# Macaron block on eight cores: a three-hop norm, held-back clearing, stage-wise priorities, and Silu in the last FFN run

## Chip, cores and metric

The kernel runs on all 8 cores of one Trainium2 chip. The 16 sequences are shared out, two to a core, and all weights go to every core; the cores don't talk to each other. The metric is the device time of the slowest core in microseconds. Before the change it is 180.85 us (median of 3 runs, 180.69 to 181.17).

## What is computed

Each sequence (256 tokens, 128 channels, float32) goes through half a step of a mixture-of-experts FFN, a differential attention, and half a step of the same FFN again:

```python
x = x + 0.5 * ffn(layernorm(x))
x = x + attn(layernorm(x))
x = x + 0.5 * ffn(layernorm(x))

# layernorm: (x - mean) / sqrt(var + 1e-5)
# ffn: scores = softmax(x @ gate_w) over 8 experts; the best two are kept and renormalised
#      y = sum_e w[:, e] * ((silu(x @ w_gate[e]) * (x @ w_up[e])) @ w_down[e])   (256 hidden)
#      and a ninth, shared expert of weight 1
# attn: 16 query heads and 4 key heads of 8 channels; q and k get an RMS norm, a rotary turn with
#      a radius, q a gain; each head is cut in halves (q1, k1, v1), (q2, k2, v2), each causal:
#      y = concat(a1 - lp * a2, a1 + lp * a2) @ Wo.T
```

## The kernel before

A core holds its two sequences (b = 0, 1) in `x_sb` as two tiles of 128 tokens each. There are four FFN runs of nine experts (f = 0 to 3: sequences 0 and 1 ahead of attention, then 0 and 1 after it) and two attentions. A norm has the number l = 0 to 5: 0 and 1 ahead of FFN runs 0 and 1, 2 and 3 ahead of the attentions, 4 and 5 ahead of FFN runs 2 and 3.

**Norm.** `stats` and `moments` on VectorE give mean and variance, `lifted` (L878, L879) the negated mean and the variance plus epsilon, `power` on GpSimd the power -0.5 (L642) and its product with the negated mean (L643), `normed` on ScalarE the normalised tile `xn` (L717, two activations). TensorE transposes it (`turn_x`, L1196), ScalarE and VectorE split it into a high and a low part of 'fp32r' (`x_hi`, L723, and `x_lo`, L883).

**Products.** A float32 product is three matmuls in fp32r: high with high, low with high, high with low (helper lines L1188 to L1190). The weights are split as well, as they arrive: `split_hi` on ScalarE (L700), `split_lo` on VectorE (L847), one expert at a time.

**FFN.** Per expert c: `gate_proj` and `up_proj` (12 matmuls of 256 columns), an activation on ScalarE, `hidden` on VectorE (L989), which multiplies by the up part, for all but the shared expert `weigh` on VectorE (L998), which multiplies by the routing weights, and `down_proj` (L1257, 4 matmuls in the trace). `hid` has three buffers, so a down projection must be done before the third next `hidden`. In runs 0 and 1 the activation is Silu (L746); in runs 2 and 3 (`TANH_RUNS`) it is Tanh (L744), and `silu_mul` on VectorE (L980) makes Silu of it, since Tanh shares a table of ScalarE with Exp and run 2 overlaps the second attention. Routing is a chain of some twenty small VectorE steps from `gate_max` (L888) to `weights_lo` (L973), then a transposition, and `spread` (L1225), which lays each expert's weights out over all partitions with the help of the constant `pick`.

**Attention.** After `project`: `mean_sq`, `guess` (a first value of 1/sqrt by an integer shift, L1021, and a subtraction from a magic number, L1023) and nine `newton` steps on VectorE, `rotate` on GpSimd, `scale_heads`, then `stack_hi` and `stack` for each half (L1060 to L1063, L1072, L1073), which place queries and keys, high and low, side by side in `qs` and `ks`. These must have been cleared by GpSimd (`clear_q`, L597; `clear_v`; `clear_k`, L610). Then come transpositions, scores, row maxima (L1092), the transposed scores (`mix`), Exp (L794), causal clearing on GpSimd (L684) and the product with the values.

**Start.** GpSimd makes the identity, clears `qs`, `ks` and `v1`, and makes `before`, `rank_bar` and `pick` (`make_ranks`, L576 to L584). TensorE runs 10 dummy matmuls (`warm_up`, L1184) and 5 more after the first transposition. SyncE issues all loads: `x` of sequence 0, the small constants, experts 0 and 1, `x` of sequence 1, the other experts, the attention weights.

**Order.** Nothing is ordered by hand. `plan()` is a list scheduler that runs when the kernel is built. It knows the steps, what each waits for, a cost for each (`PARTS`), earliest times for loads and clears (`LOADED`, `CLEARED`), and picks for each engine, among the steps ready soonest, the one with the longest path to the end plus a preference (`PREFER` by name, `AHEAD` by stage, six stages: run 0, run 1, attention 0, attention 1, run 2, run 3). Each engine then executes its list in exactly that order, with semaphore waits; an instruction that waits holds up all behind it on its engine.

Of the kernel before, what the change touches and what calls it, by code (L numbers as in the profile page):

```python
# [65 lines left out]
PREFER = {
    "add_att": 4.8, "add_y": 5.5, "all_odds": -1.7, "balance": -0.8, "below_one": 104, "best_two": 1.1,
    "causal": 8, "choose": -0.1, "clear_k": -21.7, "clear_q": -8.8, "clear_v": -31.1, "combine": -5.7,
    "compare": 1.3, "count": 5, "denominators": -11.5, "down_proj": -125.7, "exp": 7.7, "gate_max": 6.4,
    "gate_proj": -96.4, "gate_tanh": -1.2, "gated_v": -21.7, "guess": -34.8, "hidden": -42.8, "inverse": -16.4,  # L70
    "invert_two": 5.5, "keep_o": -0.4, "keep_qkv": -19.8, "keep_spread": 0.2, "keep_w": -8.3, "less_max": -50.1,
    "lifted": -0.8, "load_table": -6.5, "logits": 0.6, "lower": -0.4, "make_gain": -13.2, "make_ident": 19.4,
    "make_lambda": 20.1, "make_mask": -1.4, "make_ranks": 59.7, "make_rotary": 23.4, "mean_sq": 2.6, "mix": -4,
    "moments": 0.3, "newton": 1.8, "normalise": -23.7, "normed": -73.4, "odds": -0.7, "out_proj": 5.2,
    "place_k": -10.8, "place_q": 11.6, "place_q2": -0.4, "power": 6.8, "project": 0.2, "raise_two": 29.5,
    "rotate": 2, "row_max": -15.7, "scale_heads": 8.9, "score_max": -51.3, "scores": -5.1, "shift": -6.5,
    "shift_hi": -36.3, "silu": 14, "silu_mul": -42, "split_att_hi": 24.1, "split_att_lo": 4.4, "split_gate_hi":
    17, "split_gate_lo": 0.2, "split_hi": 9.7, "split_lo": -64.8, "spread": 5.3, "stack": 6, "stack_hi": -93,
    "stats": -2.3, "sum_two": 13.7, "times_lambda": 13.7, "turn_k": 2.4, "turn_o": -63.6, "turn_q": -155.5,
    "turn_q2": 0.1, "turn_w": 18.7, "turn_x": 8, "turn_y": 2.7, "turn_ya": 26.7, "up_proj": 3.9, "values": -1.1,  # L80
    "warm_up": 0.8, "weigh_v": -184.7, "weights": 2.5, "weights_hi": -29, "weights_lo": 26, "x_hi": 1.1, "x_lo":
    -7.5, "y_out": -4.9, "ya_hi": 16.5, "ya_lo": 2.5,
# [43 lines left out]

# [1297 lines left out]
```

## Time and profile before

| | |
|---|---|
| device time, median of 3 runs | 180.85 us |
| the profiled execution: its own time | 180.73 us |
| its span on the slowest core (176.8 to 179.0 us over the cores) | 179.0 us |
| TensorE matmul busy | 164.5 us (92%) |
| VectorE busy | 135.8 us (76%) |
| ScalarE busy | 94.3 us (53%) |
| GpSimd busy | 53.3 us (30%) |

The span runs from the first to the last instruction; about 1.7 us lie around it. L numbers are lines of the kernel. Matmuls are pipelined: the distance between the starts of two is what one costs, while the durations shown overlap, so that a TensorE busy to 92% still has slack. The page cuts the span into 40 slices and gives the busy share of each in tenths:

```profile
PE   6429999999999988989998999999999999999992
DVE  0464879864568996999996999866768989887870
ACT  3246456213942219578789667769845251362210
POOL 7979200000249202086450605725500100000000
```

TensorE (PE) has a gap in the second and third slice, 4.5 to 13.4 us, and small ones near the 16th. VectorE (DVE) is fullest between 67 and 110 us. GpSimd (POOL) has its work at the start and in the attentions.

### The profile page before, as it was taken

Reading aid. Unit: us, or ns where it says so; the run is one execution under the profiler, and the core shown is the slowest. Engines: PE = TensorE matmul, PEld = TensorE weight load, DVE = VectorE, ACT = ScalarE, POOL = GpSimd, SP = SyncE. Lnnn points to the kernel's source line nnn. Section 1 sums busy time; section 2 is a strip of 40 time slices with the busy share of each in tenths; the row PEclk is TensorE's granted clock in tenths of the full one; section 3 lists DMA queues with packets and bytes.
Section 4 is the critical chain, followed back from the end, with each engine's and each line's share of the span. In section 5 each row is a group of like instructions: output and inputs, shape, how many; then the busy total and the mean of one; then the engine's idle time right before and its main releaser. Section 6 shows DMA issues by size and latency. Waiting matters only on the chain.

```text
span 179.0 us, 3368 instructions; the slowest of 8 cores (176.8 to 179.0 us)
## 1 busy us (share of the span) xinstructions
PE 164.5 (92%) x1079; PEld 131.0 (73%) x1079; DVE 135.8 (76%) x427; ACT 94.3 (53%) x192; POOL 53.3 (30%) x123
## 2 busy tenths in 40 slices
PE   6429999999999988989998999999999999999992
PEld 5129898998999965445664577568768998999981
DVE  0464879864568996999996999866768989887870
ACT  3246456213942219578789667769845251362210
POOL 7979200000249202086450605725500100000000
PEclk9999999999999999999999999999999999999998
DMA  4996000000000000000000000000000000010001
GB/s 81 265 305 237 8 0 5 0 0 0 5 0 2 4 2 0 0 0 0 4 0 2 4 0 0 4 2 0 4 0 2 0 4 0 0 29 4 0 0 29
DMA packets 2688, 4.48 MB, mean 25 GB/s; under 512 B 368, under 2 KB 1520, under 8 KB 2672
## 3 DMA queue, kind: packets, MB, share of 16 engines
q1 hardware_dynamic: 2672, 4.27, 8.3%
q8 instruction: 9, 0.15, 0.4%
q14 instruction: 7, 0.06, 0.1%
HBM read 4.01 MB, written 0.26 MB: 24 GB/s over the span
## 4 chain that ended last, share of the span: by engine, by line
PE 50%; ACT 2%; DVE 1%; issue 1%; DVEq 0%; ACTq 0%
PE bank L1257 9%; PE bank L1188 6%; PE bank L1190 5%; PE bank L1189 5%; PE bank L1328 4%; PE bank L1317 4%; PE bank L1343 4%; PE bank L1316 3%; PE bank L1331 2%; PE bank L1357 2%; PE bank L1347 2%; PE bank L1225 1%; ACT kb L769 1%; PE bank L1292 1%; ACT q L777 1%
## 5 line engine op out<-in xcount | busy, mean ns | idle before, releaser
L1188 PE MATMUL bank<-x_hi,w_hi 128*128 128x256 f32 x144 | 47.9, 332 | 0.4 <-ACT act_g L746 0.4
L1189 PE MATMUL bank<-x_hi,w_lo 128*128 128x256 f32 x144 | 41.0, 285 | 0.0
L1190 PE MATMUL bank<-x_lo,w_hi 128*128 128x256 f32 x144 | 41.0, 284 | 0.0
L1257 PE MATMUL bank<-hid,w_raw 128*128 128x256 f32 x144 | 36.7, 380 | 0.2 <-DVE hid L998 0.2
L1092 DVE TENSOR_REDUCE mx<-bank 128x4 f32<-128x512 f32 x48 | 31.0, 683 | 4.3 <-PE bank L1317 4.0
L989 DVE TENSOR_TENSOR hid<-act_g,bank 128x512 f32<-128x512 f32 x36 | 24.6, 683 | 11.1 <-PE bank L1190 8.8
L684 POOL TENSOR_SCALAR_AFFINE_SELECT probs<-probs 128x256 f32<-128x256 f32 (+1 forms) x48 | 22.9, 486 | 26.4 <-ACT probs L794 25.2
L1188 PEld LDWEIGHTS bank<-x_hi,w_hi 128*128 128x128 f32 x144 | 28.0, 194 | 3.6 <-issue 1.3
L1189 PEld LDWEIGHTS bank<-x_hi,w_lo 128*128 128x128 f32 x144 | 28.1, 195 | 0.7
L1190 PEld LDWEIGHTS bank<-x_lo,w_hi 128*128 128x128 f32 x144 | 27.9, 194 | 0.0
L794 ACT ACTIVATE probs<-bank 128x512 f32<-128x512 f32 x48 | 26.4, 604 | 1.9 <-PE bank L1331 1.0
L1257 PEld LDWEIGHTS bank<-hid,w_raw 128*128 128x128 f32 x144 | 24.7, 189 | 3.1 <-DVE hid L998 0.6
L1317 PE MATMUL bank<-kb,q 128*128 128x512 f32 x48 | 23.4, 525 | 0.0
L998 DVE TENSOR_TENSOR hid<-hid,w_all 128x512 f32<-128x512 f32 x32 | 21.9, 686 | 0.6
L744 ACT ACTIVATE act_g<-bank 128x512 f32<-128x512 f32 x18 | 10.8, 602 | 19.0 <-PE bank L1190 18.9
L746 ACT ACTIVATE act_g<-bank 128x512 f32<-128x512 f32 x18 | 10.8, 597 | 18.5 <-PE bank L1190 13.2
L642 POOL TENSOR_TENSOR rstd<-rstd,minus_half 128x2 f32<-128x2 f32 x6 | 4.2, 701 | 50.1 <-DVE rstd L879 50.1
L980 DVE SCALAR_TENSOR_TENSOR act_g<-act_g,bank 128x512 f32<-128x512 f32 x18 | 12.3, 685 | 4.6 <-ACT act_g L744 4.4
L1316 PE MATMUL bank<-mask_b,ident_b 128*128 128x512 bf16 x32 | 12.3, 385 | 1.3 <-ACT kb L769 0.5
L1328 PE MATMUL bank<-q,kb 128*128 128x512 f32 x32 | 12.4, 430 | 0.4 <-ACT q L785 0.3
L1317 PEld LDWEIGHTS bank<-kb,q 128*128 128x128 f32 x48 | 9.3, 193 | 1.3 <-issue 1.1
L735 ACT COPY w_all<-bank 128x512 f32<-128x512 f32 x16 | 8.5, 595 | 3.2 <-PE bank L1225 3.2
(153 smaller groups left out, 251.6 us busy)
## 6 DMA issues: line engine op xcount, KB each, us to landing
w_raw<-in_experts_dram SPq DMA_DIRECT2D x9, 384.0 KB, 9.4
x_sb<-in_x_dram SPq DMA_DIRECT2D x2, 128.0 KB, 4.1
out_dram<-x_sb SPq DMA_DIRECT2D x2, 128.0 KB, 1.9
wa_raw<-in_att_w_dram SPq DMA_DIRECT2D x1, 176.0 KB, 10.1
small<-in_small_dram SPq DMA_DIRECT2D x1, 28.0 KB, 3.1
```

Source lines behind the costliest of these rows:

```text
L684: g.affine_select(out=v, in_=v, compare_op=ALU.is_ge, fill=0.0, base=0, pattern=pat, channel_multiplier=-1).then_inc(causal_done, 1)
L794: read_bank(s.activation(probs[:, hp % 2, j, :], ps_of("mix", b, u)[:], ACT.Exp, scale=float(HALF) ** -0.5), "mix", b, u)
L989: v.tensor_tensor(hid[:, c % 3, :], act_g[:, c % 2, :], u_ps[:], ALU.mult).then_inc(hid_done, 1)
L998: v.tensor_tensor(hv, hv, wv, ALU.mult).then_inc(weighed_dve, 1)
L1092: read_bank(v.tensor_reduce(mx[:, b, c, half, rep, :], ps_of("scores", b, u)[:].rearrange("p (r k) -> p r k", r=KVH), AX.X, ALU.max), "sco ...
L1188: t_.matmul(o, a_hi, m_hi, start=start, stop=False)
L1189: t_.matmul(o, a_lo, m_hi, start=False, stop=False)
L1190: return t_.matmul(o, a_hi, m_lo, start=False, stop=stop)
L1257: ins = t_.matmul(y_ps[:, 0:SEQ], w_raw[:, e, 2, k], hid[:, c % 3, m], start=n == 0 and h == 0, stop=n == NE - 1 and h == 1)
L1316: t_.matmul(o, ident_b[:], mask_b[:], start=True, stop=False)
L1317: t_.matmul(o, q1[:, half, rep, qt * P:(qt + 1) * P], kb[:, b, half, :, kt * P:(kt + 1) * P], start=not diagonal, stop=True).then_inc(unit ...
L1328: ins = t_.matmul(o[:], kb[:, b, half, j, 0:P], q2[:, half, i0:i0 + 2, :], start=True, stop=True)
```

## The change

- **Norm.** `lifted` is gone. `power` on GpSimd adds epsilon itself and takes the power; the product with the mean is gone. `normed` moves from ScalarE to VectorE, as one subtract-and-multiply for each of the two tiles. The hops between engines are VectorE, GpSimd, VectorE.
- **Clearing.** The three clears of each sequence wait for both first norms (`xn_done`) and are planned behind them. `make_ranks` is cut in two; `make_pick` makes `pick` apart, and only `spread` waits for it.
- **Warm-up.** 13 and 2 dummy matmuls in place of 10 and 5.
- **Guess.** Two steps in place of three: the shift goes, and the multiplier of the integer becomes -0.5.
- **Stacking.** `stack_hi` has 4 copies a half in place of 8 (keys for both tiles at once, queries to both places at once), `stack` 3 subtractions in place of 4.
- **Silu.** `TANH_RUNS` is now run 2 alone: run 3 has one Silu activation per expert and no `silu_mul`; the table for Silu has to be loaded once more after the last Exp.
- **Priorities.** `PREFER` has a value per name and stage in place of one per name, `AHEAD` other values; some costs and due times of the plan are changed with them.
- `hidden` waits for the same three things in another order, and `normalise` has a wait more.

```diff
-TANH_RUNS = (2, 3)
+TANH_RUNS = (2,)
...
-WARM_UP = (10, 5)
+WARM_UP = (13, 2)
...
-AHEAD = (-308.7, -464.8, -40.9, -35.1, -24.5, -43.8)
+AHEAD = (-105.6, -141.3, 2.6, 5.5, -2.2, 487.6)
...
-CLEARED = {"q": (0.6, 20.0), "v": (0.6, 60.0), "k": (20.0, 30.0), "mask": 50.0}
-LOADED = {"x": 5.2, "small": 4.5, "expert": 6.4, "next": 1.75, "att": 21.5}
+CLEARED = {"q": (9.0, 20.0), "v": (9.0, 60.0), "k": (20.0, 30.0), "mask": 40.0}
+LOADED = {"x": 5.0, "small": 4.7, "expert": 6.95, "next": 1.5, "att": 21.5}
...
-    step(G, "make_ranks", at=4.0)
+    step(G, "make_ranks", at=0.8)
+    step(G, "make_pick", at=0.8)
...
-        step(V, "lifted", l, after=[("moments", l)])
-        step(G, "power", l, after=[("lifted", l), ("make_ident",)])
-        step(S, "normed", l, after=[("power", l), ("turn_x", l - 2) if l >= 2 else None])
+        step(G, "power", l, after=[("moments", l), ("make_ident",)])
+        step(V, "normed", l, after=[("power", l), ("turn_x", l - 2) if l >= 2 else None])
...
+    for b in range(BATCH):
+        for part in "qvk":
+            step(G, "clear_" + part, b, after=[("normed", BATCH - 1)], at=CLEARED[part][b])
...
-                g.memset(before[:], 1.0)
                 for e in range(E):
                     g.memset(rank_bar[:, :, e:e + 1], e - (E - 3.0))
-                self_.done(g.memset(pick[:].bitcast(F32), 0.0))
+                self_.done(g.memset(before[:], 1.0))
                 g.affine_select(out=before[:], in_=before[:], compare_op=ALU.is_gt, fill=0.0, base=0,
...
+            def make_pick():
+
+                self_.done(g.memset(pick[:].bitcast(F32), 0.0))
                 one_row = dict(compare_op=ALU.not_equal, fill=1.0, pattern=[[-1, E], [0, P]], channel_multiplier=1)
...
             def clear_q(b):
 
+                pool.wait_ge(xn_done, BATCH)
                 g.memset(qs[:, b].bitcast(F32), 0.0).then_inc(q_cleared, 1)
...
-                self_.done(g.tensor_tensor(rstd[:, p], rstd[:, p], minus_half[:], ALU.pow))
-                g.tensor_tensor(less_mean[:, p], less_mean[:, p], rstd[:, p], ALU.mult).then_inc(rstd_done, 1)
+                self_.done(g.tensor_scalar(rstd[:, p], mv[:, p, :, 1], LN_EPS, None, ALU.add))
+                g.tensor_tensor(rstd[:, p], rstd[:, p], minus_half[:], ALU.pow).then_inc(rstd_done, 1)
...
-                act.wait_ge(rstd_done, l + 1)
-                if l >= 2:
-                    act.wait_ge(xT_done, l - 1)
-                for j in range(SUB):
-                    ins = s.activation(xn[:, p, j, :], x_sb[:, b, j, :], ACT.Identity, bias=less_mean[:, p, j:j + 1],
-                                       scale=rstd[:, p, j:j + 1])
-                ins.then_inc(xn_done, 1)
...
-                made["moments", l] = self_.mark(ins)
-
-            def lifted(l):
-
-                p = l % 2
-                self_.after(made["moments", l])
-                v.tensor_scalar(less_mean[:, p], mv[:, p, :, 0], -1.0, None, ALU.mult)
-                v.tensor_scalar(rstd[:, p], mv[:, p, :, 1], LN_EPS, None, ALU.add).then_inc(stats_done, 1)
+                ins.then_inc(stats_done, 1)
+
+            def normed(l):
+
+                p, b = l % 2, l % BATCH
+                dve.wait_ge(rstd_done, l + 1)
+                if l >= 2:
+                    dve.wait_ge(xT_done, l - 1)
+                for j in range(SUB):
+                    ins = v.tensor_scalar(xn[:, p, j, :], x_sb[:, b, j, :], mv[:, p, j, 0:1], rstd[:, p, j:j + 1],
+                                          ALU.subtract, ALU.mult)
+                ins.then_inc(xn_done, 1)
...
-                elif k == 1:
-                    ins = v.tensor_scalar(bits(mt), bits(mt), 1, None, ALU.logical_shift_right)
                 else:
-                    ins = v.tensor_scalar(bits(mr), bits(mt), -1, RSQRT_MAGIC, ALU.mult, ALU.add)
+                    ins = v.tensor_scalar(bits(mr), bits(mt), -0.5, RSQRT_MAGIC, ALU.mult, ALU.add)
...
+                rk_ = keys_of(half)
+                for c in (0, 8):
+                    v.tensor_copy(ks[:, :, half, :, c:c + 4], rk_)
+                for j in range(SUB):
+                    rq_ = queries_of(half, j).rearrange("p (i o) r d -> p i r o d", o=1)
+                    ins = v.tensor_copy(qs[:, b, j, half, :, :, 0:8].rearrange("p i r (o d) -> p i r o d", o=2),
+                                        rq_.broadcast_to((P, REP, KVH, 2, HALF)))
...
+                v.tensor_tensor(ks[:, :, half, :, 4:8], keys_of(half), ks[:, :, half, :, 0:4].bitcast(F32), ALU.subtract)
+                for j in range(SUB):
+                    ins = v.tensor_tensor(qs[:, b, j, half, :, :, 8:12], queries_of(half, j),
+                                          qs[:, b, j, half, :, :, 0:4].bitcast(F32), ALU.subtract)
```

## Rows read from the trace of the kernel before

**Rows 1.** Stretches; columns: stretch, length, busy (x instructions) per engine, clock, DMA

```profile
0.00:6.26 6.26, 4.63 (x10) 3.14 (x10) 1.19 (x7) 1.79 (x3) 5.23 (x24) 1.00 0.58 135
...
6.26:12.37 6.11, 0.01 (x1) 0.00 (x0) 2.94 (x9) 2.68 (x6) 4.79 (x8) 1.00 1.01 295
...
65.70:81.05 15.35, 13.02 (x69) 7.46 (x69) 13.55 (x50) 11.27 (x25) 5.10 (x12) 1.00 0.00 0
```

**Rows 2.** Start in order of time; columns: start us, us, engine, line, operation, idle before

```profile
4.87 0.94 POOL L579 MEMSET pick<- 16x1024 f32 x1
...
5.55 0.30 DVE L879 TENSOR_SCALAR rstd<-mv 128x2 f32<-128x2 f32 x1
...
7.36 1.35 POOL L584 TENSOR_SCALAR_AFFINE_SELECT pick<-pick 16x1024 fp32r<-16x1024 f32 x1
...
8.68 0.69 POOL L642 TENSOR_TENSOR rstd<-rstd,minus_half 128x2 f32<-128x2 f32 x1
...
9.46 0.20 POOL L643 TENSOR_TENSOR less_mean<-less_mean,rstd 128x2 f32<-128x2 f32 x1
...
10.92 0.62 ACT L700 CAST w_hi<-w_raw 128x512 fp32r<-128x512 f32 x1 [2.65 <-DMA w_raw<-in_experts_dram]
...
11.44 0.88 ACT L717 ACTIVATE xn<-x_sb,less_mean,rstd 128x128 f32<-128x128 f32 x2
...
12.37 0.69 PE L1196 MATMUL bank<-ident_r,xn 128*128 128x128 f32 x2 [6.11 <-ACT xn L717]
...
14.99 0.41 PE L1188 MATMUL bank<-x_hi,w_hi 128*128 128x256 f32 x1
...
15.21 0.41 PE L1189 MATMUL bank<-x_hi,w_lo 128*128 128x256 f32 x1
```

**Rows 3.** The same view, two matmuls later on

```profile
21.52 0.28 PE L1188 MATMUL bank<-x_hi,w_hi 128*128 128x256 f32 x1
...
21.64 0.28 PE L1189 MATMUL bank<-x_hi,w_lo 128*128 128x256 f32 x1
```

**Rows 4.** The same view, routing's first step, first weighted down projection

```profile
17.58 0.17 DVE L888 TENSOR_REDUCE lmax<-bank 128x2 f32<-128x16 f32 x1 [0.81 <-PE bank L1190]
...
30.05 1.02 PE L1257 MATMUL bank<-hid,w_raw 128*128 128x256 f32 x4
```

**Rows 5.** The same view of VectorE, stacking of sequence 0

```profile
64.51 0.17 DVE L1060 CAST ks<-qn 128x16 fp32r<-128x16 f32 x1
...
65.94 0.17 DVE L1072 TENSOR_TENSOR ks<-qn,ks 128x16 fp32r<-128x16 f32 x1
...
66.83 0.41 DVE L1003 TENSOR_TENSOR x_sb<-x_sb,bank 128x256 f32<-128x256 f32 x1
```

**Rows 6.** Chain of waits; columns: start us, us, what

```profile
79.50 0.33 DVE mt L1021
```

**Rows 7.** ScalarE in order of time, an expert of run 1, of run 3

```profile
58.96 0.60 ACT L746 ACTIVATE act_g<-bank 128x512 f32<-128x512 f32 x1 [1.64 <-PE bank L1190]
...
169.54 0.60 ACT L744 ACTIVATE act_g<-bank 128x512 f32<-128x512 f32 x1 [1.78 <-PE bank L1190]
```

**Rows 8.** ScalarE and VectorE in time, Exp's table load, start of run 3

```profile
77.41 1.28 ACT L794 ACT_TABLE_LOAD   x1
...
78.71 1.58 ACT L794 ACTIVATE probs<-bank 128x512 f32<-128x512 f32 x3
...
149.65 0.60 ACT L744 ACTIVATE act_g<-bank 128x512 f32<-128x512 f32 x1 [0.48 <-PE bank L1190]
...
151.78 0.68 DVE L980 SCALAR_TENSOR_TENSOR act_g<-act_g,bank 128x512 f32<-128x512 f32 x1
```

**Rows 9.** GpSimd: two groups by line (count, busy us, mean ns), a norm

```profile
L597 POOL MEMSET qs<- 128x2048 f32 x2 | 3.6, 1800 | 0.0
...
L684 POOL TENSOR_SCALAR_AFFINE_SELECT probs<-probs 128x256 f32<-128x256 f32 (+1 forms) x48 | 22.9, 486 | 26.4 <-ACT probs L794 25.2
...
46.12 0.72 POOL L642 TENSOR_TENSOR rstd<-rstd,minus_half 128x2 f32<-128x2 f32 x1 [27.15 <-DVE rstd L879]
```

More of the change, by code:

```diff
@@ L66 @@
+NO_LEAD = (0,) * 6
 PREFER = {
[L67 to L81, printed above, removed]
@@ new lines @@
+    0, -4.3, -11.3), "denominators": (0, 0, 18.6, -0.1, 0, 0), "down_proj": (-33.1, -3.3, 0, 0, -113.9, -13.5),
+    "exp": (0, 0, -26, -18.7, 0, 0), "gate_max": (1.5, 2.1, 0, 0, -1.2, 0.7), "gate_proj": (0.4, 0.1, 0, 0,
+    25.1, -10.6), "gate_tanh": (35, 3.1, 0, 0, -5.1, -24.1), "gated_v": (0, 0, 7.6, 5.3, 0, 0), "guess": (0, 0,
+    -15.7, 15.9, 0, 0), "hidden": (0.2, -1.3, 0, 0, -48.4, 19.8), "inverse": (-6.5, -16.1, 0, 0, 0.1, 6.7),
+    "invert_two": (7.9, -0.1, 0, 0, -5.6, -6.5), "keep_o": (0, 0, 2.6, -17.6, 0, 0), "keep_qkv": (0, 0, 3.6,
@@ new lines @@
+    -36, 0, 0), "keep_spread": (0.8, -45.4, 0, 0, -5.6, -4.1), "keep_w": (30.9, 0.4, 0, 0, -2.1, 5.7),
+    "less_max": (-3.4, -1.6, 0, 0, -6.3, 0.2), "load_table": (-13.8, 0, 0, 0, 0, 0), "logits": (11.8, -11.4, 0,
+    0, 16.9, -20.8), "lower": (-9.8, 33.7, 0, 0, 3, -8.2), "make_gain": (12.2, 0, 0, 0, 0, 0), "make_ident": (9,
+    0, 0, 0, 0, 0), "make_lambda": (-5.4, 0, 0, 0, 0, 0), "make_mask": (37.1, 0, 0, 0, 0, 0), "make_pick":
+    (-11.9, 0, 0, 0, 0, 0), "make_ranks": (-4.9, 0, 0, 0, 0, 0), "make_rotary": (-44.4, 0, 0, 0, 0, 0),
@@ new lines @@
+    "mean_sq": (0, 0, 3.7, -0.9, 0, 0), "mix": (0, 0, 0.3, -4.4, 0, 0), "moments": (-5.4, 7.7, 8.3, 2.8, 6.5,
+    5.3), "newton": (0, 0, 3.8, 1.1, 0, 0), "normalise": (0, 0, -7.5, -10.4, 0, 0), "normed": (20.8, 27.4, 9.8,
+    -1.2, -13.5, -6.5), "odds": (-1.9, -1, 0, 0, -3.5, 1.4), "out_proj": (0, 0, 9.6, -4.8, 0, 0), "place_k": (0,
+    0, -8.2, -7.6, 0, 0), "place_q": (0, 0, 11.8, -1, 0, 0), "place_q2": (0, 0, -4.7, -21.9, 0, 0), "power":
+    (8.4, 6.8, -24.5, 0.6, 14.7, 24), "project": (0, 0, 25.6, 2.1, 0, 0), "raise_two": (4.5, 1.8, 0, 0, 3.7,
@@ new lines @@
+    -22.9, 0, 0, -6.7, -3), "turn_ya": (0, 0, -8.1, 12.8, 0, 0), "up_proj": (2.2, 2.9, 0, 0, 1.9, -0), "values":
+    (0, 0, -62.3, -59.3, 0, 0), "warm_up": (0.9, 0, 0, 0, 0, 0), "weigh_v": (0.3, 8.4, 0, 0, 1.1, 6.3),
+    "weights": (4.8, 1.7, 0, 0, -0.6, 4.4), "weights_hi": (10.2, -2.4, 0, 0, 2.6, 1.2), "weights_lo": (-7.5,
+    16.7, 0, 0, -19.3, -21.8), "x_hi": (7.2, -50.3, 5.3, -7, -40.7, 6.5), "x_lo": (-28.2, -13.5, -1.8, -12.7,
+    6.1, -9), "y_out": (-0.2, -5.8, 0, 0, -16, 5.6), "ya_hi": (0, 0, -5.6, 0.1, 0, 0), "ya_lo": (0, 0, -8.6, 1,
@@ L83 @@
+    0, 0),
 }
@@ L138, in step @@
         key = (name, *args)
-        engine_of[key], start_from[key], ahead[key] = engine, at, AHEAD[stage] + PREFER.get(name, 0)
+        engine_of[key], start_from[key], ahead[key] = engine, at, AHEAD[stage] + PREFER.get(name, NO_LEAD)[stage]
         needs[key] = [k for k in after if k is not None]
@@ L154, in plan @@
     step(G, "make_lambda", at=60.0)
-    for b in range(BATCH):
-        for part in "qvk":
-            step(G, "clear_" + part, b, at=CLEARED[part][b])
     step(S, "load_table", after=[("make_ident",)])
@@ L194, in gate @@
         for q in range(E // 2):
-            step(T, "spread", f, q, after=[("keep_w", f)])
+            step(T, "spread", f, q, after=[("keep_w", f), ("make_pick",)])
             step(S, "keep_spread", f, q, after=[("spread", f, q)], frees_bank=("spread", f, q))
@@ L223, in attention @@
         step(V, "mean_sq", b, after=[("keep_qkv", b)])
-        for k in range(3):
+        for k in range(2):
             step(V, "guess", b, k, after=[("guess", b, k - 1) if k else ("mean_sq", b), last("scale_heads", b - 1)])
         for k in range(3 * NEWTON):
-            step(V, "newton", b, k, after=[("newton", b, k - 1) if k else ("guess", b, 2), ("make_gain",)])
+            step(V, "newton", b, k, after=[("newton", b, k - 1) if k else ("guess", b, 1), ("make_gain",)])
         step(G, "rotate", b, after=[("keep_qkv", b), ("make_rotary",), last("scale_heads", b - 1)])
@@ L284, in parts_of @@
         e, name = engine_of[k], k[0]
-        found = [(float(w.rstrip("rpbw")), w[-1] if w[-1] in "rpbw" else "") for w in PARTS[e][name].split()]
+        found = [(float(w.rstrip("rpbw")), w[-1] if w[-1] in "rpbw" else "") for w in PARTS[e].get(name, "").split()]
         if name == "scores" and S_UNITS[k[2]][2] != 1:
             found.append((MASK_COST, ""))
+        if name == "warm_up":
+            found = [(WARM_MATMUL * WARM_UP[k[1]], "")]
         if name == "causal" and k[2] % PER_HP >= KVH:
@@ L685, in causal @@
                                 pattern=pat, channel_multiplier=-1).then_inc(causal_done, 1)
[L687 removed]
+            does = {"make_ident": make_ident, "make_ranks": make_ranks, "make_pick": make_pick, "make_mask": make_mask, "clear_q": clear_q,
                     "clear_v": clear_v, "clear_k": clear_k, "make_rotary": make_rotary, "make_gain": make_gain,
```

62 lines of the change are left out of this document (35 added, 27 removed), and 13 rows, old and new, of the table PARTS.

## Prediction

> **What bounds the kernel now.** I read the table of stretches first, then the start in order of time, then the late stretches one by one. TensorE carries the kernel: from 81 us on the chain of waits is mostly its matmuls. It has four weak places. First, it idles from 6.26 to 12.37 us [rows 1] until it gets its first normalised tile [rows 2]. Second, it then works for a while at the lower clock of 1.2 GHz: at 14.99 us two matmuls of 256 columns start 0.22 us apart, at 21.52 us 0.12, which is 2.4 GHz [rows 2, 3]. (The granted clock of this core reads 1.00 all along, but the starts of the matmuls say otherwise. Ahead of this stretch TensorE had idled for six microseconds.) Third, it idles 2.3 of the 15.4 us between 65.7 and 81.05, where one FFN run has ended and the first attention isn't flowing yet [rows 1]. Fourth, an expert of the last FFN run takes 2.38 us (ScalarE's 0.60 and the 1.78 before it), where one in a Silu run takes 0.60 + 1.64 = 2.24 [rows 7]. VectorE is the partner that usually releases it.
>
> Why is the first tile so late? The statistics of sequence 0 are aggregated by 5.5 us, when VectorE is at the step behind them, but GpSimd is still making `pick` until 8.71 and raises to the power only at 8.68. Its result is there at about 9.6; ScalarE, however, has the split of the third expert next in its order, waits for that expert's DMA until 10.92, and normalises only from 11.44 [rows 2]. So 6 us pass between statistics and transposition, of which 0.69 (power), 0.20 (its product) and 0.88 (normalising) are work.
>
> **Part 1: norm in three hops, clearing held back, first warm-up longer.** GpSimd no longer clears `qs` (1.80 us [rows 9]), `ks` and `v1` ahead of `make_ranks`. Its `make_pick` then follows at about 2.4 us, and the three pieces of it that took until 8.71 when started at 4.87 (3.84 us) end by about 6.0. The power can then run: an add, for which the trace has no such row on GpSimd, bounded by nothing (it replaces a product of about 0.2) and by the power's own 0.69; I take 0.2, as the operands are as small as the product's. That gives 6.0 + 0.2 + 0.69 = 6.9 us. VectorE then normalises. A 128x128 operation there lies between its 0.17 us (16 columns a partition) and 0.41 us (256, from PSUM) [rows 5]; I take 0.27, and 0.5 for the two that make a tile. So the tile is ready at 7.4, and sits in ScalarE's queue no more. The dummy matmuls, 13 at 0.46 (ten took 4.63 [rows 1]), end at 7.6. From transposition to the free path for gate_proj(0) it was 12.37 to 13.92 for `x_hi` and `x_lo`, but two of the five further dummies held TensorE until 14.99 [rows 2]; with two dummies (0.9) only the 1.6 us count: gate_proj(0) starts at 7.6 + 1.6 = 9.2 instead of 14.99, a gain of 5.8. Of this 0.4 goes back: VectorE has two tiles to normalise (1.0) in this crowded stretch and drops the two pairs of small steps (0.3 a pair). **-5.4 us.**
>
> Does all that follows move with it? The first expert's weights are there at 6.3, the third's at 10.92 [rows 2], and TensorE needs the third one at the earliest two experts after 9.2, that is at 9.2 + 2 x 12 x 0.12 = 12.1 at the high clock. What then ends last is routing: its VectorE chain began at 17.58, and the first weighted expert's down projection came at 30.05 [rows 4]. It starts from the logits, which move with gate_proj(0). Ends for the transfer of the gain: 3 us if the clock stays low or the chain is held up, 7 us if the logits go ahead of gate_proj(0) (12.5 us from logits to 30.05, from 10.5 instead of 17.5). I keep 5.4, the shift itself. The held-back clearing (about 9 us of GpSimd in all) now lies behind the second norm, where GpSimd idled 27.15 us up to 46.12 [rows 9]; it costs nothing, and must be done by 64.5 for `stack_hi` [rows 5]. Queued behind its new wait are only other clears and constants.
>
> On the later norms the hop from VectorE's small steps and ScalarE's 0.88 fall away, and 0.5 comes onto VectorE, which now waits in its order for GpSimd. Two-sided: -0.5 or +1.0 us each for four norms; none of them stands on the long chain, so I take 0 and keep both ends.
>
> **Part 2: guess and stacking.** The 16 copies that took 64.51 to 65.94 (0.09 apart) become 8 with twice the elements, bounded by 8 x 0.09 and by no saving; the 8 subtractions from 65.94 to 66.83 become 6 [rows 5]. TensorE has little else then, so the 0.3 and 0.2 us count. The guess's shift drops out: 0.33 us on the long chain for sequence 1 [rows 6]; for sequence 0 it lay beside FFN work. **-0.8 us** (0 to -1.4).
>
> **Part 3: Silu in the last run.** Nine VectorE products of about 0.69 go. TensorE doesn't get them all: its period per expert falls from 2.38 to 2.24 us [rows 7], over seven steady experts **-1.0 us** (0 to -1.3). Silu needs a table load. The load ahead of Exp took 1.28 us, and the next activation started at 78.71, straight behind it [rows 8]. Put ahead of the first Silu at 149.65 it ends by about 150.9 and Silu by 151.5; today the product on VectorE starts only at 151.78 [rows 8]. It is hidden; without that cover 1.28. The Trainium skill ("ScalarE: Activation LUTs", section "What ACT_TABLE_LOAD costs") puts a drain of 1.38 us on top of such a load. By it Silu would end at 152.9, 0.4 us after today's product, and the sum would be worse by that; the trace shows no such gap.
>
> **Part 4: priorities by stage.** They reorder all queues. No row prices that. What it can win at most is near the idle 2.3 us of the third weak place [rows 1]; what it can lose is bounded by the rivals below. I take 0.
>
> **Sum.** -5.4 - 0.8 - 1.0 = -7.2 us. The profiled execution took 180.73 (span 179.0) and becomes 173.5; the median of the runs, 180.85, becomes 173.65, say 173.6.
>
> **Rivals.**
> A, the forecast: 173.6, itself within 171.8 and 175.2. Chance 0.50.
> B, the early start is partly absorbed: the clock falls again in the little work between the warm-up and 9.2 us, or the routing chain stands behind splits that wait for DMA. Twelve matmuls an expert at 0.22 instead of 0.12 cost 1.2 us each; over two experts 2.4. Start gain 3.0: 176.0. For it: TensorE ran low at 15 us, after its pause [rows 1, 2]. Against: the pause shrinks from six to under two. Chance 0.20.
> C, routing gains more than gate_proj, and the idle 65.7 to 81 is partly filled: -1.6 and -1.0 more, 171.0. Chance 0.12.
> D, the port. The VectorE step at 5.55 took 0.30 us beside a GpSimd memset [rows 2] where its like takes about 0.17 [rows 5]: sharing costs. If two steps of routing each had to sit out a clear of 1.80 us [rows 9], the start would give back 3.6: 177.2. The Trainium skill ("SBUF — State Buffer", section "SBUF: two separate sides") has exactly this rule: the pair shared by VectorE and GpSimd is locked for a whole instruction. The row shows a slowdown, not a full block. Chance 0.04.
> E, VectorE stops at the four later norms for add and power, 1.0 us each: 177.6. Chance 0.06.
> F, **slower**: the same stops, but with GpSimd's causal selects ahead of the power (0.49 each [rows 9]), two or three a time, so 2.2 us for each norm while TensorE drains: 4 x 2.2 = 8.8, thus 182.4. It decides from 1.8 us per norm. Against it: VectorE has slack in two of the four places. Chance 0.04.
> G, the change doesn't do what it says: normalising stands behind a split that waits for DMA at 10.92, and the start stays. Then parts 2 and 3 alone give 179.0. Chance 0.02.
> H, F and the gains cancel to within 0.3%: 0.02.
>
> **How the numbers follow.** A measurement of this kernel tells 0.3% (0.5 us) from no change. Faster: A, B, C, D, E, G = 0.94; same 0.02; slower 0.04. The range leaves out G, H, F and the outer parts of C and E: 170.6 to 177.8.
>
> **What would show it.** First transposition at 7.4 to 8.5 us and gate_proj at about 9.2; matmuls 0.12 apart well before 20 us; first down projection of a weighted expert near 24.6; copies of `stack_hi` in about 1.1 us; a period of 2.24 us in the last run with one 1.28 us table load beside TensorE work. Wrong would be: VectorE idle on GpSimd at the norms of the attention stage, or gate_proj early but down projections near 28.

## The result, and the profile after

The changed kernel takes **182.28 us** (median of 4 runs, 182.09 to 183.25) against 181.0 for the kernel before, run beside it on the same chip: ratio **1.007, interval 1.0047 to 1.0092**. It is slower by 0.7%. The forecast was 173.6 with a range up to 177.8. The profiled execution took 182.19 us for a span of 180.5. In some executions the cores of one die run at a lower clock and the time is some per cent longer (196.95 us once in experiment 11); ratios and intervals leave those out. Spans and clocks by core, of the changed kernel:

```profile
core 0: 173.9 us, clock 0.987
core 1: 175.0 us, clock 0.979
core 2: 180.5 us, clock 0.962
...
core 7: 174.9 us, clock 0.978
```

Before, the eight cores lay between 176.8 and 179.0 us. Now seven lie between 173.9 and 175.4 and one at 180.5, and the metric is the slowest core. Which core it is changes: core 2 here, core 1 in the second run (180.4), core 3 in the third (180.7), cores 1 and 3 in the fourth (181.5 each).

**What the odd core does.** All engines in order of time from 20 us, first on core 2, then on core 1:

```profile
20.38 1.82 POOL L638 MEMSET kb<- 128x2048 f32 x1
...
21.11 4.62 DVE L991 CAST w_parts<-w_tok 128x16 fp32r<-128x16 f32 x1
22.14 1.81 POOL L624 MEMSET qs<- 128x2048 f32 x1
23.89 1.81 POOL L638 MEMSET kb<- 128x2048 f32 x1
...
25.99 0.29 PE L1236 MATMUL bank<-ident_r,w_parts 128*16 128x128 f32 x2 [3.60 <-DVE w_parts L995]
...
29.02 0.41 PE L1210 MATMUL bank<-x_hi,w_lo 128*128 128x256 f32 x1
29.23 0.41 PE L1211 MATMUL bank<-x_lo,w_hi 128*128 128x256 f32 x1
```

```profile
21.06 1.81 POOL L638 MEMSET kb<- 128x2048 f32 x1
21.65 1.24 DVE L991 CAST w_parts<-w_tok 128x16 fp32r<-128x16 f32 x1
```

`weights_hi` (L991) is a VectorE copy of 16 columns. Before the change it took 0.17 us, at 24.73, long after the clears, which ended at 18.97. Now the clears, held back, lie exactly over it. On core 1 it takes 1.24 us and ends with the `kb` clear; on seven of the eight cores it is 1.2 to 1.9. On core 2 it doesn't get in at the end of the first clear nor of the second; it ends at 25.73, with the third. Routing stands still meanwhile, and TensorE idles 3.60 us. Then it pays again: from 28.6 to 34.1 us its 256-column matmuls start 0.21 us apart where core 1 has 0.12, that is 1.2 GHz in place of 2.4. The table of stretches (columns as in [rows 1]) has the granted clock, the third number from the end: 0.78 and 0.93 on core 2, shown first, and 1.00 on core 1:

```profile
24.00:30.00 6.00, 4.01 (x22) 3.66 (x23) 5.47 (x13) 2.90 (x6) 1.69 (x1) 0.78 0.01 1
30.00:60.00 30.00, 30.00 (x185) 26.69 (x184) 20.41 (x57) 10.54 (x22) 7.71 (x23) 0.93 0.00 1
```

```profile
24.00:30.00 6.00, 5.73 (x38) 5.05 (x37) 5.48 (x14) 3.99 (x9) 2.40 (x2) 1.00 0.00 1
30.00:60.00 30.00, 30.00 (x203) 27.01 (x201) 22.75 (x76) 10.05 (x20) 7.71 (x23) 1.00 0.00 1
```

The transposed weights of run 0 (`keep_w`) are 2.8 us later on core 2 than on core 1 (26.31 against 23.51), the end of run 0 (`y_out`) 5.45 later (45.11 against 39.66), and so it stays to the end: 2.8 by the wait, 2.65 in the stretch behind it. Most of the 2.65 is the clock: 5.5 us of matmuls 0.21 apart would have taken 3.1 at 0.12, an estimate of 2.4 us lost.

The Trainium skill ("SBUF — State Buffer", section "SBUF: two separate sides") names this mechanism: a VectorE instruction in a two-port mode and any GpSimd instruction want the same pair of ports, which is a lock and not a split; whichever starts first has it for the whole instruction. On core 1 the trace agrees: the copy ends 0.02 us after the clear.

**What the other cores do.** The start on core 1 of the changed kernel, in order of time; these rows answer to [rows 2, 3]:

```profile
4.53 1.08 POOL L610 TENSOR_SCALAR_AFFINE_SELECT pick<-pick 16x1024 fp32r<-16x1024 f32 x1
...
6.40 0.23 POOL L670 TENSOR_SCALAR rstd<-mv 128x2 f32<-128x2 f32 x1 [0.79 <-DVE mv L889]
...
7.47 0.60 DVE L899 TENSOR_SCALAR xn<-x_sb,mv,rstd 128x128 f32<-128x128 f32 x2 [1.15 <-POOL rstd L671]
...
9.11 0.49 DVE L882 BATCH_NORM_STATS2 st<-x_sb 128x6 f32<-128x128 f32 x2 [1.04 <-DMA x_sb<-in_x_dram]
9.52 0.68 DVE L865 TENSOR_TENSOR w_lo<-w_raw,w_hi 128x512 fp32r<-128x512 f32 x1
10.11 0.42 DVE L905 TENSOR_TENSOR x_lo<-bank,x_hi 128x256 fp32r<-128x256 f32 x1
...
10.67 0.29 PE L1209 MATMUL bank<-gw_hi,x_hi 128*128 128x8 f32 x1 [1.65 <-DVE x_lo L905]
...
12.25 0.41 PE L1210 MATMUL bank<-x_hi,w_lo 128*128 128x256 f32 x1
12.46 0.41 PE L1211 MATMUL bank<-x_lo,w_hi 128*128 128x256 f32 x1
```

The three hops are as fast as reckoned. But `x_lo` stands on VectorE behind `stats(1)`, which waits 1.04 us for the DMA of the second sequence, and a split. TensorE idles 1.65 us and then runs at the low clock until 17 us.

**Milestones**, us, medians of the eight cores of a profiled execution (each column a kernel; the last two come from experiments 5 and 8):

| | before | after | stats moved | Silu, old order |
|---|---|---|---|---|
| first transposition | 11.79 | 8.12 | 8.12 | 11.69 |
| gate_proj(0) | 14.41 | 11.90 | 10.24 | 14.31 |
| `keep_w`(0) | 25.93 | 23.52 | 20.09 | 24.84 |
| `keep_qkv` of attention 0 | 50.75 | 48.41 | 45.05 | 49.67 |
| `keep_qkv` of attention 1 | 75.12 | 75.09 | 71.76 | 74.03 |
| `ya_hi` of attention 1 | 136.31 | 133.28 | 129.94 | 135.37 |
| last `y_out` | 174.42 | 171.39 | 168.06 | 172.94 |
| `keep_w`(0) to the end | 148.49 | 147.87 | 147.97 | 148.10 |

An undisturbed core gains 3.0 us. The start itself varies by about 1 us between executions: the kernel of the last column is the kernel before up to run 3, and its `keep_w`(0) came at 24.84 and not at 25.93. The spans say the same 3.0, though: their median is 178.0 before and 175.0 after. Everything behind the first weights is 0.6 us shorter in all. What lies between moves to and fro, 2.3 us longer from one `keep_qkv` to the next and 3.0 shorter from there to `ya_hi`. That is mostly other work put there: on core 1 TensorE has 166 matmuls in the first of these stretches in place of 143, and 411 in place of 425 in the second. The last stretch, from `ya_hi` to the last `y_out`, is as long as before, 38.11 us, though Silu now stands in it.

### The profile page after: what moved, and what is told of

The parts are those of the page before. It is cut to its first block and busy times, and to the rows that moved or that the text cites. A ratio compares the mean times of both kernels' runs of the same rounds, so it can differ in the third digit from the quotient of the medians.

```text
span 180.5 us, 3328 instructions; the slowest of 8 cores (173.9 to 180.5 us)
## 1 busy us (share of the span) xinstructions
PE 168.5 (93%) x1075; PEld 135.1 (75%) x1079; DVE 132.7 (74%) x396; ACT 89.9 (50%) x181; POOL 52.3 (29%) x123
## 5 line engine op out<-in xcount | busy, mean ns | idle before, releaser
L1211 PE MATMUL bank<-x_lo,w_hi 128*128 128x256 f32 x144 | 42.0, 292 | 0.0
L1278 PE MATMUL bank<-hid,w_raw 128*128 128x256 f32 x144 | 38.8, 399 | 0.0
L1011 DVE TENSOR_TENSOR hid<-act_g,bank 128x512 f32<-128x512 f32 x36 | 27.8, 772 | 13.2 <-PE bank L1211 10.8
L763 ACT ACTIVATE act_g<-bank 128x512 f32<-128x512 f32 x27 | 16.2, 599 | 33.2 <-PE bank L1211 33.2
L1278 PEld LDWEIGHTS bank<-hid,w_raw 128*128 128x128 f32 x144 | 26.5, 200 | 2.9
L1211 PEld LDWEIGHTS bank<-x_lo,w_hi 128*128 128x128 f32 x144 | 28.6, 199 | 0.0
L1338 PE MATMUL bank<-kb,q 128*128 128x512 f32 x48 | 22.2, 524 | 0.2 <-DVE mx L1111 0.2
L670 POOL TENSOR_SCALAR rstd<-mv 128x2 f32<-128x2 f32 x6 | 1.7, 289 | 57.5 <-DVE mv L889 57.5
L1337 PE MATMUL bank<-mask_b,ident_b 128*128 128x512 bf16 x28 | 10.8, 386 | 0.5 <-DVE mx L1111 0.3
L865 DVE TENSOR_TENSOR w_lo<-w_raw,w_hi 128x512 fp32r<-128x512 f32 x9 | 10.0, 1108 | 0.0
L819 ACT COPY o_sb<-bank 128x512 f32<-128x512 f32 x8 | 4.8, 605 | 8.6 <-PE bank L1368 8.6
## 6 DMA issues: line engine op xcount, KB each, us to landing
wa_raw<-in_att_w_dram SPq DMA_DIRECT2D x1, 176.0 KB, 10.2
```

The source lines that it names most:

```text
L763: s.activation(act_g[:, c % 2, :], g_ps[:], ACT.Silu).then_inc(g_read, 1)
L1011: v.tensor_tensor(hid[:, c % 3, :], act_g[:, c % 2, :], u_ps[:], ALU.mult).then_inc(hid_done, 1)
L1211: return t_.matmul(o, a_hi, m_lo, start=False, stop=stop)
L1278: ins = t_.matmul(y_ps[:, 0:SEQ], w_raw[:, e, 2, k], hid[:, c % 3, m], start=n == 0 and h == 0, stop=n == NE - 1 and h == 1)
L1338: t_.matmul(o, q1[:, half, rep, qt * P:(qt + 1) * P], kb[:, b, half, :, kt * P:(kt + 1) * P], start=not diagonal, stop=True).then_inc(unit ...
```

## Experiments

Lines in the diffs are those of the changed kernel unless it says otherwise; "in its order" means that the planned lists of the engines were kept as they were and only the named step was moved.

**1. All clears later**

```diff
-                pool.wait_ge(xn_done, BATCH)
+                pool.wait_ge(wtok_done, BATCH)
```

> The changed kernel, in which GpSimd's clears wait until the routing weights of both sequences are made, about 33 us, in place of both first norms. Nothing else differs. Theory P (port): the small copy weights_hi on VectorE waits for back-to-back memsets of GpSimd; without them it takes 0.17 us on all cores, no core idles over 1 us near 22 us, the slowest core ends near 174 to 175 and the time is 176 to 177. Rival C (clock): the slow core is one whose clock falls in the thin early work, whatever GpSimd does; then one or two cores still end 5 us after the others and the time stays near 182. Rival R (order): the new order starves TensorE; time stays at 182 as well, with a copy of 0.17 us.

Measured: 179.04 us, ratio to before 0.987 (0.984 to 0.990), spans 175.1 to 177.5, no odd core; L991 takes at most 0.18 us everywhere. The lock is gone, but the time is 2 us above the 176 to 177 expected: the clears now run to 44.3 us, and the power of norm 2 starts only behind them:

```profile
42.50 1.82 POOL L638 MEMSET kb<- 128x2048 f32 x1
44.40 0.22 POOL L670 TENSOR_SCALAR rstd<-mv 128x2 f32<-128x2 f32 x1
```

In the changed kernel it began at 42.98. Held back this far, the clears cost 1.4 us at norm 2.

**2. `weights_hi` in another form, nothing else**

```diff
-                made["weights_hi", f] = self_.mark(v.tensor_copy(w_parts[:, :, 0:E], w_tok[:]))
+                made["weights_hi", f] = self_.mark(v.tensor_tensor(w_parts[:, :, 0:E], w_tok[:], w_tok[:], ALU.max))
```

> The changed kernel with weights_hi as a tensor_tensor maximum of w_tok with itself in place of a copy; the clears stay where they are. Theory P: what waits is an operation that takes the port pair shared with GpSimd; with two inputs from SBUF beside a memset it does not, so it takes 0.17 to 0.2 us while the memset of kb runs, and the time falls to 176 to 177. If any VectorE step that happens to fall beside the memsets waits, it takes 1.2 to 4.6 us as before and the time stays near 182. Rivals C and R: no change, 182.

Measured: **177.3 us**, ratio 0.978 (0.974 to 0.981), spans 172.2 to 175.5. Same value, same place, same order; in order of time on core 1:

```profile
20.72 1.81 POOL L638 MEMSET kb<- 128x2048 f32 x1
21.19 0.17 DVE L991 TENSOR_TENSOR w_parts<-w_tok 128x16 fp32r<-128x16 f32 x1
```

The clear runs on and the step takes 0.17 us. So it is the form of the VectorE instruction that needs what GpSimd holds: the copy does, one with two inputs beside a memset doesn't. This one line turns a loss of 0.7% into a gain of 2.2%; it is worth 5 us of 182. The Trainium skill, in the section named above, limits the lock for two inputs to GpSimd instructions that read SBUF; a memset reads nothing, and the row agrees.

**3. Clears early again, plan made anew**

```diff
-CLEARED = {"q": (9.0, 20.0), "v": (9.0, 60.0), ...
+CLEARED = {"q": (0.6, 20.0), "v": (0.6, 60.0), ...
-                pool.wait_ge(xn_done, BATCH)
```

> The changed kernel with the clears planned and placed as before the change (no wait, first ones from the start). The first clear of qs stands ahead of the first power, so the first transposition comes 1.5 to 2 us later than in the changed kernel, at about 9. The other three long clears run at about 12 to 19 us, ahead of weights_hi. Theory P: no long copy, all cores alike, time 177 to 179. Rivals C and R: 182 or more, since the start is later and the rest as slow.

Measured: 207.8 us, ratio 1.140 (1.134 to 1.147). Changing a clear's time makes the planner order everything anew. On core 1 TensorE is busy for 8.1 of the 15 us from 105 to 120, where it has 15.0 in the changed kernel. As an undoing of one part it says nothing; experiment 11 does half of it in the same order. It does show the lock on another step, `below_one`, in order of time on core 1, a scalar operation of 16 columns beside a `qs` clear:

```profile
15.69 1.83 DVE L947 TENSOR_SCALAR th<-th 128x16 f32<-128x16 f32 x1
15.70 1.80 POOL L623 MEMSET qs<- 128x2048 f32 x1
```

On seven cores it takes 1.83 to 1.84 us, to the end of that clear. On core 7 it takes 3.58, to the end of the next one: this operation, too, can lose a handover.

**4. Silu alone on the kernel before, plan made anew**

```diff
-TANH_RUNS = (2, 3)
+TANH_RUNS = (2,)
```

> The kernel before with one part of the change: Silu in the last FFN run. By the prediction: period of an expert in the last run 2.24 us in place of 2.38, one more table load of 1.28 us that is hidden, 1.0 us faster (179.9), at least 0, at most 1.3. A rival: the load is exposed and the gain is lost, 180.9 to 182.

Measured: 181.9 us, ratio 1.002 (0.9996 to 1.005): no change. The period falls to 2.25 us, but in the new order `ya_hi` of attention 1 comes at 140.1 in place of 136.3.

**5. `stats(1)` behind `x_lo(0)`, on top of experiment 2, in its order**

```diff
+    move("vector", ("stats", (1,)), ("x_lo", (0,)))
```

> The kernel of e2 in exactly its order, but the statistics of sequence 1, which wait on VectorE for the DMA of x until 8.6 us with x_lo of sequence 0 queued behind them, stand behind x_lo. Theory H (head of line): x_lo comes 1.2 us earlier, logits at about 8.8 and gate_proj(0) at about 10.5 in place of 11.5 to 12.8; 176.1 to 176.8. Rival D (the early start is paced by the DMA of the weights and the splits behind it): gate_proj(0) is earlier but the first weighted down projection stays at 26 to 27 us, and the time at 177.3.

Measured: **175.0 us** (174.2 to 176.4), ratio **0.970 (0.964 to 0.975)**: the best version, ahead of both kernels. Spans of the profiled execution 171.4 to 172.5. In order of time on core 1:

```profile
9.01 0.42 DVE L912 TENSOR_TENSOR x_lo<-bank,x_hi 128x256 fp32r<-128x256 f32 x1 [0.34 <-ACT x_hi L747]
...
10.44 0.28 PE L1217 MATMUL bank<-x_hi,w_lo 128*128 128x256 f32 x1
10.56 0.28 PE L1218 MATMUL bank<-x_lo,w_hi 128*128 128x256 f32 x1
```

`x_lo` comes 1.1 us earlier than in the changed kernel, and the pause of TensorE ahead of the logits falls from 1.26 us in experiment 2 (1.65 in the changed kernel) to 0.55, and the slow stretch is gone with it: the matmuls start 0.12 apart at once. One step moved by two places is worth 3.1 us of `keep_w`(0) over experiment 2 on this core (23.05 to 19.96), 1.3 by gate_proj(0) and 1.8 in the stretch that is slow there and isn't here.

**6. Every core made to wait out the clears** (on top of experiment 2)

```diff
+                else:
+                    dve.wait_ge(k_cleared, BATCH)
```

> The kernel of e2 (whose weights_hi needs no port) with an explicit wait: the first weights_hi waits until all clears of kb are done, on every core. That is the wait which one or two cores of the changed kernel fall into by the port. Theory P: all eight cores now end like the slow core of the changed kernel, 179.5 to 181 us, and the time is 181.5 to 182.5. If the slow core had another cause, the cores end 2.8 us later than in e2 at most, about 178, and the time is 180.

Measured: 185.6 us, ratio 1.027 (1.024 to 1.030), spans 180.2 to 184.0. What one core suffered in the changed kernel now befalls all, though nothing is locked, and more: 181.5 to 182.5 was expected. Core 1, in order of time:

```profile
26.24 0.38 PE L1238 MATMUL bank<-ident_r,w_parts 128*16 128x128 f32 x2 [5.20 <-DVE w_parts L997]
...
26.74 0.41 PE L1212 MATMUL bank<-x_hi,w_lo 128*128 128x256 f32 x1
```

The idle time is longer than on the odd core (5.20 against 3.60), and the low clock lasts from 26.4 to 35.7 us.

**7. The same, with 16 dummy matmuls in the pause**

```diff
+                    for _ in range(16):
+                        t_.matmul(..., ident_r[:], ..., start=True, stop=True)
                 pe.wait_ge(wtok_done, f + 1)
```

> The kernel of e7 with 16 dummy matmuls of 512 columns on TensorE during that wait, ahead of the first turn_w, so that the clock of TensorE has no idle stretch to fall in. If half of the loss is the clock (matmuls 0.20 us apart for some 6 us on the slow core), this ends 2 to 3 us earlier than e7, at 179 to 180. If the whole loss is the wait itself, it is no faster than e7.

Measured: 184.1 us, ratio 1.019 (1.013 to 1.025): 1.5 us better than experiment 6, where 2 to 3 were expected. The dummies ended at 25.2, two us short of the weights. Core 1:

```profile
21.40 3.83 PE L1238 MATMUL bank<-ident_r 128*128 128x512 f32 x16
27.27 0.29 PE L1242 MATMUL bank<-ident_r,w_parts 128*16 128x128 f32 x2 [2.04 <-DVE w_parts L997]
...
30.18 0.41 PE L1212 MATMUL bank<-x_hi,w_lo 128*128 128x256 f32 x1
```

The low clock lasts from 29.8 to 35.6, that is 5.8 us in place of 9.3. Filling the pause in part gave back part of the clock.

**8. Silu on the kernel before, in exactly its order**

```diff
-TANH_RUNS = (2, 3)
+TANH_RUNS = (2,)        # the plan still made with (2, 3), silu_mul of run 3 dropped
```

> The kernel before, in exactly its order on every engine, with Silu in the last FFN run and its nine products on VectorE left out. By the prediction 1.0 us faster, 179.9. If the planner's new order in e4 cost nothing, this is like e4, no change.

Measured: 180.6 us, ratio 0.998 (0.996 to 1.000). From `ya_hi` of attention 1 to the last `y_out` the median core takes 37.57 us in place of 38.11. The period falls to 2.24 us as forecast, ScalarE on core 1, answering to [rows 7, 8]:

```profile
146.90 1.28 ACT L748 ACT_TABLE_LOAD   x1
148.20 0.60 ACT L748 ACTIVATE act_g<-bank 128x512 f32<-128x512 f32 x1
...
164.66 0.60 ACT L748 ACTIVATE act_g<-bank 128x512 f32<-128x512 f32 x1 [1.64 <-PE bank L1192]
```

but only four intervals of the run before had the 2.37 us period (162.43 to 171.90), not seven: 4 x 0.13 = 0.5. The activation follows the table load at once (146.90 + 1.28 = 148.18), so the drain that the Trainium skill adds ("ScalarE: Activation LUTs", section "What ACT_TABLE_LOAD costs") is not to be seen here either.

**9. `stats(1)` moved, but the copy kept, in its order**

```diff
+    move("vector", ("stats", (1,)), ("x_lo", (0,)))     # w_parts still by tensor_copy
```

> The changed kernel exactly in its order, weights_hi still a copy, and only stats(1) moved behind x_lo(0) on VectorE (as in the 175.0 us version, which also had weights_hi with two inputs). There the two-input form began at 18.10 us and the first 2048-column kb clear at 18.20. If the two causes are independent and the copy is exposed only while a clear runs, the copy now comes 0.1 us ahead of the clears on most cores and nothing is locked: spans 171.5 to 172.5 there, and near 177 only on a core where the clear came first (rstd(1) early or weights late). The time is then 175 if all eight cores win and 179 to 180 if one loses: I take 175.2 us, ratio 0.970, with a chance of 3 in 10 of 179 or more. If moving stats(1) were worth nothing without the other edit, the time stays at 182.

Measured: **181.6 us** (median of six, 175.75 to 182.26). I expected the copy to slip in ahead of the clears, at 175. On cores 0, 4 and 7 it did begin 0.09 to 0.10 us ahead of the `kb` clear and still took 1.93. Core 2 lost three times over. First core 0, then core 2:

```profile
18.64 1.93 DVE L998 CAST w_parts<-w_tok 128x16 fp32r<-128x16 f32 x1
18.68 0.13 POOL L640 MEMSET v<- 128x16 f32 x1
18.73 1.80 POOL L645 MEMSET kb<- 128x2048 f32 x1
```

```profile
18.37 1.82 POOL L645 MEMSET kb<- 128x2048 f32 x1
18.80 4.91 DVE L998 CAST w_parts<-w_tok 128x16 fp32r<-128x16 f32 x1
```

On core 0 a small clear of `v` lies between the start of the copy and the `kb` clear, and the split ahead of the copy on VectorE (18.03, 0.68 us) ran until 18.71, so the pair may already have been taken when the copy's turn came. Core 5 had the same order, 0.10 us ahead, and its copy took 0.17 us; there the small clear took 0.18 in place of 0.13.

Spans are 171.8 to 172.8 and, on core 2, 178.4. In five of the six runs a core or two stand at 178.4 to 180.5 and the rest at 171 to 174; in the sixth none does, and that run took 175.75. So the best start is worth nothing while one core in eight loses the port.

**10. Each 2048-column clear in four pieces, in its order**

```diff
+                for n in range(4):
+                    ins = g.memset(t[:, 512 * n:512 * n + 512], 0.0)
```

> The changed kernel exactly in its order, but each 2048-column clear of qs and kb is four memsets of 512 columns (some 0.53 us each by the ks clear, so about 2.0 us instead of 1.81 for the four). Same bytes, same place in GpSimd's order. If the copy weights_hi waits for the memset in hand and then takes its turn, it waits at most 0.5 us on every core, TensorE does not fall idle for 3.6 us, and the time is about 178 (spans 173 to 175.5, ratio 0.98). If it is a matter of who wins each handover, there are now twelve handovers instead of three and the longest wait seen is one of: short (0.5) or up to the 6 us of all pieces together on a core that loses them all; then one core is again at 180 or more and the time stays at 182. I expect the first.

Measured: 176.56, 177.08, 182.98 and 183.33 us. In the profiled run (177.08) the copy takes 0.17 to 1.04 us; on core 1 it begins 0.45 us into the four pieces, which start at 21.58 and take 1.95 together, and ends about where the second does:

```profile
22.03 0.57 DVE L999 CAST w_parts<-w_tok 128x16 fp32r<-128x16 f32 x1
```

In the two long runs one core stands at 181.3 and 181.6. Shorter locks make the common wait short; the spans suggest that they don't keep a core from losing them all, but neither long run has a trace.

**11. Batch 0's clears first again, the others held back, in its order**

```diff
+    move("gpsimd", ("clear_q", (0,)), ("make_ident", ()))
+    move("gpsimd", ("clear_v", (0,)), ("clear_q", (0,)))     # ... and these two no longer wait for xn_done
```

> The changed kernel exactly in its order, with the two clears of batch 0 (qs 1.81 us; ks and v 1.2 us) put back right behind make_ident on GpSimd and without their wait; the other three clears stay held back. It prices what holding back is worth at the start. GpSimd does 2.9 us more before the ranks and the pick table, whose last select ended at 5.6 us and now ends at 8.5; the power (0.23 + 0.72) then starts at 8.5 instead of 6.4 on most cores, so the first transposition is at about 10.2 instead of 8.12 and gate_proj(0) at 13.7 instead of 11.9 (2 us later). Behind it the kb, qs, kb clears come together again at about 19 to 24 us while weights_hi is now some 2 us later (22.5), so it meets the second or third of them instead of the first: a wait of 1 to 3 us on all cores. Sum: 182.3 again if a slow core appears or 180.5 (ratio 0.998) if the lock ends with the last clear; under the theory that held-back clears are free the start alone would give 177 + 2.

Measured: **178.25 us**, ratio 0.986 (0.982 to 0.990), spans 175.5 to 176.5. First transposition at 10.32 and gate_proj(0) at 13.14, 2.2 and 1.2 us later than in the changed kernel (reckoned: 2 for both); the clears now end at 23.3 in place of 26.4, and the copy meets only the last of them, on core 6 the longest:

```profile
21.52 1.82 POOL L646 MEMSET kb<- 128x2048 f32 x1
22.17 1.19 DVE L999 CAST w_parts<-w_tok 128x16 fp32r<-128x16 f32 x1
```

With no further clear to lose to, no core is odd. Half of the hold-back undone makes the changed kernel 4 us faster.

**12. Tanh and its product back in the best version, in its order**

```diff
-TANH_RUNS = (2,)
+TANH_RUNS = (2, 3)      # the plan still made with (2,), silu_mul(c) put ahead of hidden(c)
```

> The 175.0 us version (changed kernel, weights_hi with two inputs, stats(1) behind x_lo(0)) in exactly its order, with the last run's activation put back to Tanh and one product per expert on VectorE, ahead of hidden(c). There is no table load at the start of the last run then. It prices Silu in the new order, where TensorE's period per expert in the last run was 2.30 us: the product adds 0.6 us of VectorE and a hop between ScalarE and hidden(c). If the period goes to the 2.38 of the kernel before, six steady experts cost 0.5 us, and the thin start of the run (149 to 155 us) may cost as much again: 175.5 to 176.0, ratio to the kernel before 0.972 to 0.975. That is the theory that Silu is worth about 0.5 to 1.0 us. The rival, that it is worth nothing because TensorE sets the pace of the last run in this order, gives 175.0 and a period of 2.30 still.

Measured: 182.3 us, ratio to before 1.008 (1.005 to 1.011): 7 us worse than experiment 5, where 0.5 to 1.0 was expected. From `ya_hi` to the last `y_out` core 1 takes 45.3 us in place of 38.1. The period did become 2.38, which is 0.5 of it; the rest comes at the start of the run, in order of time:

```profile
145.58 0.68 DVE L1012 SCALAR_TENSOR_TENSOR act_g<-act_g,bank 128x512 f32<-128x512 f32 x1
146.32 0.38 PE L1219 MATMUL bank<-x_hi,w_hi 128*128 128x256 f32 x1 [2.38 <-DVE act_g L1012]
```

The product reads the gate bank behind a row of routing steps, and the next gate_proj waits for it, 2.38 us here and 2.00 at 150.86. But the product's place in VectorE's order was put in by hand, right ahead of `hidden`, and not planned; so this prices a bad place for the product and not Silu in the new order. Silu for Tanh is worth 0.5 us in the old order (experiment 8); in the new one its worth isn't shown.

## Why the prediction was wrong, step by step

- **"It costs nothing"**, of the held-back clearing. This is the step that failed. I asked who waits behind the clears and by when they must be done, and not what runs beside them. The clears ran beside a VectorE copy that routing waits for, and one core was held for 4.62 us. Experiment 2 shows the price: 5.0 us of the metric. Without it the time is 177.3, inside the forecast's range; the other 3.7 us to the forecast's 173.6 come from the terms below.
- **Rival D** had the mechanism, with a chance of 0.04 and 177.2 us. I set it aside because a VectorE step beside a memset took 0.30 [rows 2], "a slowdown, not a full block". That was a misreading: the step ended at 5.85 and the memset of `pick`, begun at 4.87, at 5.81, so it was blocked and let go. Core 5 of the kernel before shows the block in full, a VectorE step of two columns beside a GpSimd select:

```profile
6.14 1.08 POOL L583 TENSOR_SCALAR_AFFINE_SELECT pick<-pick 16x1024 fp32r<-16x1024 f32 x1
6.15 1.09 DVE L878 TENSOR_SCALAR less_mean<-mv 128x2 f32<-128x2 f32 x1
```

D's price, twice 1.80, was for two steps held once each; the slowest core had one step held for 4.62 and 2.65 behind it. The event befalls about one core in six (5 of 32 in the four runs, by their spans), and with eight cores it was in all four runs.
- **Part 1, the norm: right in its hops.** Forecast: power from 6.0 and done at 6.9, tile ready at 7.4. On core 1 `pick` was done by 5.6, ahead of the 6.0 forecast, but the power began only at 6.40, because the statistics came then; the tile was ready at 8.1. On core 2 the transposition was at 7.31.
- **Part 1, the sum: mis-sized.** -5.4 rested on gate_proj(0) of core 1 going from 14.99 to 9.2. It came at 11.89. The logits cost 1.2 us at the low clock ahead of it; the rest is `x_lo` behind `stats(1)`, whose DMA wait I had not looked for on VectorE. Rival B described it well ("the routing chain stands behind splits that wait for DMA", "the clock falls again"), and took 3.0 for the start and 1.8 for the rest. Undisturbed cores gained 3.0 in all, 2.4 of it by `keep_w`(0), and the time without the lock is the 177.3 of experiment 2, 1.3 above B's 176.0. With `stats(1)` moved, `keep_w`(0) gains 5.8 over before, so the -5.4 was there to be had.
- **The transfer "3 us to 7 us".** `keep_w`(0) gained 2.4 on the median core, below the lower end; with experiment 5 it gained 5.8, inside.
- **Part 2, guess and stacking.** The 8 copies take 58.15 to 59.03, about 0.9 us for 1.4 [rows 5], a little better than the 1.1 forecast; what of it reached the end can't be told from the 0.6 us of all parts behind `keep_w`(0), where parts 2 and 3 had 1.8.
- **Part 3, Silu: mis-sized.** Period 2.24 in the old order as forecast, 2.30 in the new; the table load hidden. But four steady experts, not seven: -0.5 in place of -1.0 in the old order (experiment 8). In the changed kernel no gain is seen from `ya_hi` on: 38.11 us before and after.
- **Part 4, priorities 0.** The sum behind `keep_w`(0) doesn't refute it. But priorities and work aren't separate terms: experiment 3 lost 27 us against the kernel before and experiment 12 lost 7 against the best, with edits of a few us at most.
- **Rivals E and F.** The later norms cost little: VectorE waited 1.15 us at norm 2 and 0.87 at norm 4 for GpSimd, and not at all at 3 and 5. F's 182.4 lies beside the result by chance: its four stops of 2.2 us didn't happen.
- **What would show it.** The first transposition, at 8.12 on the median core, fell into its 7.4 to 8.5. gate_proj(0) missed its 9.2 by 2.7 us, and the first weighted down projection came at 26.6, between the 24.6 forecast and the 28 called wrong; that is the missing 3 us. The list had no sign for the port.

**What stays open.** Why some core loses the pair at every handover isn't known: the phase alone doesn't decide (the loser of the changed kernel began latest in the clear, 0.73 us against 0.29 to 0.59, but that of experiment 9 began 0.43 in, with winners at 0.18 to 0.54), and shorter pieces don't seem to prevent it. That the long cores of unprofiled runs are such losers is inferred from span and clock. Where the 1.5 us gained between 65.7 and 81.05 (TensorE busy 14.59 in the changed kernel, 13.02 before [rows 1]) was given back was not traced.

## What to carry to other kernels

Before moving a long GpSimd memset, list the VectorE copies and scalar operations under its new place: each can wait for it, and with clears back to back for all of them; write the critical one with two inputs, as in experiment 2. Judge a start on every core, since the slowest sets the time, and what befalls one core in six to eight was in nearly every run here. And test an edit to a planned kernel in the frozen order: made anew, the plan itself moved the time more than the edit (27 us in experiment 3).
